# First layer's recurrence: the product of gate and candidate on POOL, and DVE's order in a block

**Profiler page.** How to read it: one execution, slowest core, us unless ns; L and a number is a source line. 1 busy time by engine, 2 the same in 40 slices (tenths; PEclk the granted TensorE clock), 3 DMA queues, 4 the chain that set the end, 5 groups by cost and what they waited for, 6 DMA issues and landing times.

```text
span 857.5 us, 22578 instructions
## 1 busy us (share of the span) xinstructions
PE 681.2 (79%) x6877; PEld 506.7 (59%) x6889; DVE 628.1 (73%) x1736; ACT 485.7 (57%) x849; POOL 347.4 (41%) x256
## 2 busy tenths in 40 slices
PE   2463706878864079988977599999999999999997
PEld 1232706767752046565757586777777777777776
DVE  5598863554576989787664937888888888888887
ACT  3753603444446165737376427666666666666664
POOL 3000175004318523416050006666666666666664
PEclk9775557999995599999988559999999999999999
DMA  6700027222211230000000000000000000000000
GB/s 188 275 0 1 7 72 254 68 57 73 73 43 45 80 116 1 2 1 1 0 1 2 0 1 2 0 12 0 12 0 12 0 12 0 12 0 12 0 12 12
DMA packets 35618, 31.34 MB, mean 37 GB/s; under 512 B 4944, under 2 KB 30192, under 8 KB 35584
## 3 DMA queue, kind: packets, MB, share of 16 engines
q1 hardware_dynamic: 33536, 26.70, 9.8%
q0 software_dynamic: 2048, 4.20, 1.6%
HBM read 18.31 MB, written 12.58 MB: 36 GB/s over the span
## 4 chain that ended last, share of the span: by engine, by line
PE 60%; DVE 13%; issue 10%; POOL 7%; ACT 5%; DMA 3%; another core or an unknown queue 0%; ACTq 0%; DVEq 0%; POOLq 0%
PE ps L1198 9%; PE ps L1200 8%; PE ps L1199 8%; PE ps L1366 7%; PE ps L1368 7%; PE ps L1367 7%; POOL h_parts L497 3%; PE ps L1207 3%; PE ps L1293 2%; DMA xs_t<-xs_scratch 2%; DVE x L998 2%; POOL xs_scratch L474 2%; PE ps L1520 2%; POOL h_parts L481 2%; PE ps L1280 1%
## 5 line engine op out<-in xcount | busy, mean ns | idle before, releaser
L510 POOL TENSOR_TENSOR h_parts<-h,h_parts 128x512 f16<-128x512 f32 x128 | 208.4, 1628 | 199.8 <-DVE h_parts L1031 110.9
L636 ACT ACTIVATE h<-ps,b 128x512 f32<-128x512 f32 x256 | 167.4, 687 | 106.9 <-PE ps L1200 79.0
L1366 PE MATMUL ps<-w_parts,h_parts 128*128 (+1 forms) x1024 | 178.1, 219 | 0.6 <-DVE x L1020 0.6
L1367 PE MATMUL ps<-w_parts,h_parts 128*128 (+1 forms) x1024 | 178.0, 219 | 0.0
L1368 PE MATMUL ps<-w_parts,h_parts 128*128 (+1 forms) x1024 | 178.0, 219 | 0.0
L1020 DVE SCALAR_TENSOR_TENSOR x<-ps,comb,x 128x128 f32 (+1 forms) x512 | 143.5, 343 | 0.6 <-PE ps L1368 0.4
L1366 PEld LDWEIGHTS ps<-w_parts,h_parts 128*128 128x128 f16 x1024 | 100.2, 98 | 15.6 <-issue 0.7
L1367 PEld LDWEIGHTS ps<-w_parts,h_parts 128*128 128x128 f16 x1024 | 100.2, 98 | 14.9
L1368 PEld LDWEIGHTS ps<-w_parts,h_parts 128*128 128x128 f16 x1024 | 100.2, 98 | 0.0
L1198 PE MATMUL ps<-xT_hi,w_hi 128*128 (+1 forms) x256 | 98.1, 383 | 0.0
L1199 PE MATMUL ps<-xT_lo,w_hi 128*128 (+1 forms) x256 | 98.0, 383 | 0.0
(11 more groups left out here) (254 smaller groups left out, 1686.0 us busy)
## 6 DMA issues: line engine op xcount, KB each, us to landing
xs_scratch<-ysb SPq DMA_DIRECT2D x6, 512.0 KB, 13.1
xs_t<-xs_scratch SPq DMA_DIRECT2D x12, 256.0 KB, 3.2
ys_scratch<-ysb SPq DMA_DIRECT2D x12, 256.0 KB, 2.4
x<-in_L_attn_x_dram SPq DMA_DIRECT2D x4, 512.0 KB, 7.0
stage_a<-in_L_ffn_W_dram SPq DMA_DIRECT2D x1, 2048.0 KB, 9.3
stage_b<-in_L_ffn_W_dram SPq DMA_DIRECT2D x1, 2048.0 KB, 14.2
stage_a<-in_L_ffn_w_dram SPq DMA_DIRECT2D x1, 2048.0 KB, 11.5
stage_b<-in_L_ffn_w_dram SPq DMA_DIRECT2D x1, 2048.0 KB, 17.6
```

What stands on the lines that cost most here:

```text
L510: nc.gpsimd.tensor_tensor(h_lo[:, q, 1, :], h32[:, (q % 2) * 2 + 1, :], h_hi[:, q, 1, :], ALU.subtract).then_inc(hlo_odd, 1)
L636: nc.scalar.activation(h32[:, slot, :], ps[:, slot, :], ACT.Gelu, scale=1.0 / WS, bias=b1[:, ds(e, 1), ic]).then_inc(act_done, 1)
L1366: mm(o, h_hi[:, buf, ic, tok], both[:, 0:P], start=ic == 0, stop=False)
L1367: mm(o, h_hi[:, buf, ic, tok], both[:, P:2 * P], start=False, stop=False)
```

**Starting point.**

| what | value |
|---|---|
| time, median of three runs | 859.1 us |
| span of the profiled execution | 857.5 us |
| busy PE, DVE, ACT, POOL over the span | 681.2, 628.1, 485.7, 347.4 us |
| first and last maximum of the recurrence start at | 29.00 and 68.31 us |
| scan of block 0 ends at | 31.67 us |
| scan of block 5 ends at | 61.16 us |
| scan of block 7 ends at | 71.04 us |
| last statistics of the stage end at | 75.75 us |
| 40 to 51 us: busy DVE, ACT, PE; granted clock | 10.14, 8.07, 5.30 us; 0.82 |
| 51 to 62 us: busy DVE, ACT, PE; granted clock | 9.65, 7.27, 6.37 us; 0.81 |
| 62 to 73 us: busy DVE, ACT, PE; granted clock | 9.72, 3.43, 4.33 us; 0.66 |

**Computes.**

```python
hg = layernorm(x) @ W                      # (4, 1024, 256)
hidden, gate = split(hg, 2)
# heinsen_scan_log in closed form, token by token:
# h[s] = sigmoid(-gate[s]) * h[s-1] + sigmoid(gate[s]) * g(hidden[s])
# g(v) = v + 0.5 for v >= 0, else sigmoid(v)   ( = max(sigmoid(v), v + 0.5) )
x = x + h
```

**Change tried.** POOL takes the product (wB times wC) of all 8 blocks, once DVE has signalled the maximum (semaphore `maxed`), and signals DVE (semaphore `weighted`). DVE's list in a block becomes: maximum of i, low part of i+2, addition of i-1, scan of i, statistics.

```diff
+            for i in range(NB):
+                h = i % 2
+                pool.wait_ge(maxed, i + 1)
+                nc.gpsimd.tensor_tensor(wB[:, h, :], wB[:, h, :], wC[:, h, :], ALU.mult).then_inc(weighted, 1)
             pool.wait_ge(zinit, 16 * G * (ST // JT))
...
                     dve.wait_ge(gates, i + 1)
 
-                    link(TT(wC[:, h, :], wC[:, h, :], wD[:, h, :], ALU.max))
-                    link(TT(wB[:, h, :], wB[:, h, :], wC[:, h, :], ALU.mult))
-                    after(dve, back_t, i - 1)
-                    nc.vector.tensor_tensor_scan(hT[:, h, :], wA[:, h, :], wB[:, h, :], 0.0 if h == 0 else hT[:, 0, N - 1:N],
-                                                 ALU.mult, ALU.add).then_inc(scanned, 1)
-                    dve.wait_ge(scanned, i + 1)
+                    TT(wC[:, h, :], wC[:, h, :], wD[:, h, :], ALU.max).then_inc(maxed, 1)
                 if i + 2 < NB:
                     low_block(i + 2)
                 j = i - 1
...
                     TT(xb, ps[:, 2 + j % 2, :], xb, ALU.add).then_inc(x_added, 1)
                     dve.wait_ge(x_added, j + 1)
-                    if j % 2 == 1:
-                        token_statistics(j // 2)
+                if i < NB:
+                    h = i % 2
+                    dve.wait_ge(weighted, i + 1)
+                    after(dve, back_t, i - 1)
+                    nc.vector.tensor_tensor_scan(hT[:, h, :], wA[:, h, :], wB[:, h, :], 0.0 if h == 0 else hT[:, 0, N - 1:N],
+                                                 ALU.mult, ALU.add).then_inc(scanned, 1)
+                    dve.wait_ge(scanned, i + 1)
+                if j >= 0 and j % 2 == 1:
+                    token_statistics(j // 2)
```

More of the change, by code:

```diff
@@ L287, in build @@
         scanned = sem("scanned")
+        maxed = sem("maxed")
+        weighted = sem("weighted")
         back_t = sem("back_t")
```

**Estimate beforehand.** Bound by DVE's list with a loop through PE and ACT: block 0 +1.1, five periods +9.0, blocks 6 and 7 +0.2, about +10 us at low clock (+3.6 at high); taken +9.2, so 868.3 us, range 863.0 to 871.5.

**Outcome.** The kernel now needs 0.79% more time.

| | before | after |
|---|---|---|
| time, median of four runs each | 859.19 us (858.7 to 860.69) | 866.15 us (862.94 to 866.95) |
| span of the profiled execution | 857.5 us | 861.2 us |
| scan of block 0 ends at | 31.67 us | 32.32 us |
| scan of block 5 ends at | 61.16 us | 69.77 us |
| scan of block 7 ends at | 71.04 us | 78.97 us |

The time after is 1.0079 times that of before (95% interval 1.0056 to 1.0101), 7.0 us more. The stage of the change ends 7.55 us later in the profiled executions.

What follows compares the result with a forecast made beforehand.

Steps and rivals of the forecast that it cites:

- The period from scan to scan: Blocks 1 to 5: 7.7 us instead of 5.9 at the low TensorE clock (five add 9.0 us), 6.35 at the higher.
- The forecast's turn at the lower clock: Scan i-1 through PE and ACT to scan i: transposes end 4.36 us after the scan; 7.7 us scan to scan.
- The first block: Block 0 later by 1.1 us: POOL's product 1.63 plus about 0.2 of handover, less 0.73.
- The last two blocks: Blocks 6 and 7, which have no low part, add 0.2 us.
- The sum: Low clock: 1.1, 9.0 and 0.2 give about +10 us; +9.2 taken, all reaching the end through router and sorting.
- The way to the other side: Transposes always there for DVE's low part: shorter list saves some 0.25 us a block, 857.3 us; faster by over 0.2%: 0.03.

**Why the change cost time, and how the forecast stood.**

**Main cause.** The kernel went from 859.19 to 866.15 us because DVE's new order put the low part of block i+2 ahead of the scan of block i. That low part needs ACT's cast, the cast needs PE's transposes of block i+2, and PE takes those only after the transposes of scan i-1 and the product of block i+1. So each scan waited for a turn through three engines that begins with the previous scan: DVE stood 13.4 us for the cast where it had stood 1.6 us. With the low part alone moved back behind the scan, and POOL still making the product, the kernel took 859.64 us (1.0003 times before). With the new order alone, and DVE making the product itself, it took 868.12 us (1.0094). With the changed lists of DVE and POOL kept and only PE's transposes of the next block moved ahead of the scan's, it took 850.56 us (0.9907). These three together show the cause.

The size of the loss hangs on TensorE's clock, which was mostly at the lower of its two levels. With TensorE at the higher level throughout, a turn would have taken about 6.35 us, an estimate from the transposes of the kernel before at that level, and the five turns would have cost about 2.3 us in place of 8.0.

**The period from scan to scan.** The forecast was 7.7 us in blocks 1 to 5 with TensorE at its lower clock and 6.35 at the higher, mostly the lower. Measured: 7.61, 7.17, 7.05, 7.79 and 7.84 us, mean 7.49, against 5.90 before. The mechanism held, and its size nearly. The forecast's turn at the lower clock took 4.36 us from the end of a scan to the end of the next block's transposes, from a turn whose first transposes still ran at the higher level (0.66 us at 49.73); with all of it at the lower level it was 4.59 us (54.14 to 58.73), which is why the last two turns are over 7.7. In the second and third turn the clock rose near the end of PE's run of matmuls, which is where the shorter ones come from; the granted clock from 40 to 62 us fell from 0.82 and 0.81 to 0.70 and 0.61. The five periods cost 8.0 us; the forecast had 9.0 at the low clock throughout.

**The first block.** It was to be later by 1.1 us, with 1.63 us for POOL's product. This term was mis-sized: the product takes 1.26 us, and scan 0 ended 0.65 us later. The 1.63 came from a POOL subtraction of the same size with an fp16 input and an fp16 result, far later in the kernel; this one is fp32 throughout. Whether the types or the work beside it make the difference, no run shows.

**The last two blocks.** The forecast added 0.2 us; they gave back 1.06 us. This is the step that failed. From the end of scan 5 to the end of the last statistics the kernel took 14.59 us before and 13.53 after. Before (first fence) and after (second), on DVE and POOL from scan 5 to scan 6:

```profile
61.20 0.69 DVE L822 TENSOR_TENSOR xT_lo<-ps,xT_hi 128x512 f16<-128x512 f32 x1
61.81 0.68 DVE L855 TENSOR_TENSOR x<-ps,x 128x512 f32<-128x512 f32 x1
62.52 0.69 DVE L843 TENSOR_TENSOR wC<-wC,wD 128x512 f32<-128x512 f32 x1
63.25 0.69 DVE L844 TENSOR_TENSOR wB<-wB,wC 128x512 f32<-128x512 f32 x1
63.97 1.22 DVE L846 TENSOR_TENSOR_SCAN hT<-wA,wB 128x512 f32<-128x512 f32 x1
```

```profile
69.81 0.69 DVE L849 TENSOR_TENSOR wC<-wC,wD 128x512 f32<-128x512 f32 x1
...
70.53 0.69 DVE L856 TENSOR_TENSOR x<-ps,x 128x512 f32<-128x512 f32 x1
70.58 1.27 POOL L475 TENSOR_TENSOR wB<-wB,wC 128x512 f32<-128x512 f32 x1 [4.22 <-DVE wC L849]
...
71.94 1.23 DVE L862 TENSOR_TENSOR_SCAN hT<-wA,wB 128x512 f32<-128x512 f32 x1 [0.72 <-POOL wB L475]
```

Scan 5 to scan 6 took 4.03 us before and 3.40 after. The forecast left out that block 7's low part, which stood between these scans, had moved ahead of scan 5: those are the 0.6 us. One addition stands between the scans in both kernels, and the 0.73 us of DVE's product give way to 0.72 us of waiting for POOL. Scan 6 to scan 7 is the same within 0.05 us. From scan 7 to the last statistics it was 4.71 us before and 4.33 after, as the last addition began 1.67 and 1.28 us after the scan. The new order does not show as the cause of these 0.38 us: with the product on POOL and DVE in the order of before, that addition began 1.28 us after the scan too. Their cause stays open.

**The sum.** 0.65 + 7.96 - 1.06 = 7.55 us at the end of the stage, where the forecast had 9.2; the time grew by 7.0 us. The forecast let all of the stage's loss reach the end. Through the router and the sorting it did: POOL's first indirect DMA starts 7.55 us later. Further on the profiled execution lost 3.8 us of the delay, most of it in the second layer's mixer, with a higher granted clock there; the other three executions were slower than it by 2.6 to 4.0 us. So not all of it reached the end, and the cause of that part stays open.

**The way to the other side.** The forecast put it at 857.3 us if the transposes were always there in time, 0.25 us a block from DVE's own work falling from 4.1 to 3.9 us. That is wrongly read: with the product's 0.7 us gone DVE's own work is 3.4 us, and about 3.9 comes out only with a wait for a POOL product of 1.63 us. With the transposes taken earlier the kernel reached 850.56 us, with the blocks 4.83 us apart in place of 5.90 and the first scan 1.1 us earlier. The condition was the right one and its price far too small. Of the 1.07 us a block, DVE's rows put 0.73 to the product that left its list and about 0.32 to shorter waits: 1.04 us a block before (0.32 for the cast, 0.72 for ACT's gates), 0.72 then (0.47 for the gates, 0.25 for POOL). No run moved the transposes with DVE still making the product, so what that move alone would give the kernel before is not shown.

**POOL's product.** Alone, with DVE waiting for it between maximum and scan, it cost 861.92 against 859.43 us, 1.38 us of waiting in each block in place of 0.73 us of work. In the change it was done 1.4 to 3.5 us before it was needed in blocks 1 to 5, and only the other three scans began as it ended. The product took 1.264 us on POOL and 0.692 us on DVE, 1.83 times as long. The Trainium skill, "GPSIMD Engine Reference", section 3.1, has a two-input addition in fp32 1.96 times as long on POOL as on DVE at 2048 elements; the trace, at 512 and for a product, comes close to it.

**What to carry to other kernels.**

Before an operation is moved ahead in an engine's list, follow its input back through every other engine's list, in their order, until it meets something that this engine makes: if that is the previous turn's result, the move closes a loop, and the period becomes the length of the loop, however little work is in it. A short wait before an operation in the old order (here 1.2 and 0.39 us before two of the low parts) is a sign that its input is only just in time, and moving it ahead can make everything behind it wait. Where such a loop shows, look for the one list in which independent work stands behind dependent work: taking the next block's transposes before the scan's brought the changed kernel from 866.15 to 850.56 us.

**What the runs showed of the hardware.**

POOL's fp32 product of 128x512 took 1262 to 1274 ns in all four kernels in which POOL makes it, the same whether DVE stood still meanwhile (the kernel with the product on POOL alone) or ran its low part and its addition, which kept their 0.68 to 0.69 us. The handovers between DVE and POOL cost about 0.1 us in all, since DVE waited 1.38 us for a product of 1.26.

The granted clock was the lower one behind most of PE's long pauses. With the change PE stands idle 3.3 us in each turn (6.1 us ahead of the first), and five times of six its next product then starts at 0.43 us from matmul to matmul (the 1.2 GHz level). The sixth time the transposes at 69.83 us still went at the higher level, and the clock fell during the product behind them. In the kernel with PE's transposes moved it stands idle 1.96 and 1.00 us ahead of the transposes at 45.59 and 48.98 us, and the products behind them, at 46.09 and 49.48 us, go at about 0.21 us from matmul to matmul (the 2.4 GHz level). In the kernel before, a pause of 2.34 us was followed by transposes at the higher level (0.66 us at 49.73) and a product at the lower. The Trainium skill, "TensorE: Matmul & The Clock Gate", Part 1, has the array at 1.2 GHz after idling and at 2.4 GHz after a busy stretch. The trace agrees in the main, with the sixth run as the exception. How much of the loop's length is due to the clock was not isolated by a run. The first turn, with only its last transposes partly at the higher level, took 7.61 us; the two in which the last matmuls of the product rose too took 7.17 and 7.05, and those without 7.79 and 7.84.
